# Two batch items in one context product, over block-diagonal turned probabilities

**Trace summary.** How to read it: one execution, slowest core, us unless ns; L and a number is a source line. 1 busy time by engine, 2 the same in 40 slices (tenths; PEclk the granted TensorE clock), 3 DMA queues, 4 the chain that set the end, 5 groups by cost and what they waited for, 6 DMA issues and landing times.

```text
span 982.8 us, 21494 instructions
## 1 busy us (share of the span) xinstructions
PE 944.6 (96%) x8321; PEld 795.7 (81%) x8321; DVE 592.1 (60%) x974; ACT 462.5 (47%) x1026; POOL 411.8 (42%) x572
## 2 busy tenths in 40 slices
PE   6999999989999999999999999999999999999998
PEld 4777777966788888988897888998888888678776
DVE  5899986767544433344356433344426766999883
ACT  4677874237643333333334333333342434576565
POOL 2143346875365333333246343342422862344231
PEclk9999999999999999999999999999999999999999
DMA  9100000310011110111101110111100100000000
GB/s 298 37 23 2 2 2 22 116 54 2 1 55 50 54 50 25 37 54 48 54 7 55 50 54 21 42 49 48 54 22 18 41 14 1 1 2 6 13 6 23
DMA packets 24147, 37.15 MB, mean 38 GB/s; under 512 B 4432, under 2 KB 16528, under 8 KB 23824
## 3 DMA queue, kind: packets, MB, share of 16 engines
q1 hardware_dynamic: 24080, 36.23, 11.9%
HBM read 35.17 MB, written 1.05 MB: 37 GB/s over the span
## 4 chain that ended last, share of the span: by engine, by line
PE 74%; DVE 12%; ACT 5%; issue 4%; POOL 4%; DMA 0%; DVEq 0%; ACTq 0%; POOLq 0%
PE ps L1292 18%; PE ps L790 13%; PE ps L1309 9%; PE ps L1351 6%; PE ps L1948 5%; PE ps L890 4%; PE ps L1327 4%; PE ps L1337 2%; DVE sb L2476 2%; DVE sb L656 1%; PE ps L270 1%; DVE sb L650 1%; PE ps L2026 1%; PE ps L421 1%; PE ps L2112 1%
## 5 line engine op out<-in xcount | busy, mean ns | idle before, releaser
L837 POOL TENSOR_TENSOR sb<-sb 128x256 fp32r<-128x256 f32 (+1 forms) x128 | 102.5, 801 | 278.0 <-DMA sb<-in_heads_a 144.9
L1292 PE MATMUL ps<-sb 128*128 128x512 f32 x768 | 187.7, 396 | 1.0 <-issue 1.0
L1292 PEld LDWEIGHTS ps<-sb 128*128 128x128 f32 x768 | 139.5, 188 | 33.0 <-ACT sb L1425 3.1
L790 PE MATMUL ps<-sb 128*128 128x256 f32 x1152 | 148.4, 286 | 0.0
L790 PEld LDWEIGHTS ps<-sb 128*128 128x128 f32 x1152 | 141.4, 191 | 2.1 <-issue 0.2
L839 POOL TENSOR_TENSOR sb<-sb 128x256 fp32r<-128x256 f32 (+1 forms) x128 | 115.8, 905 | 10.0
L1522 DVE SCALAR_TENSOR_TENSOR sb<-ps,sb 128x512 fp32r<-128x512 f32 x64 | 45.1, 747 | 95.6 <-ACT sb L1458 95.5
L1309 PE MATMUL ps<-sb 128*128 128x256 f32 x768 | 99.2, 285 | 0.4 <-DVE sb L1490 0.4
L1502 DVE TENSOR_REDUCE sb<-ps 128x8 f32<-128x520 f32 x32 | 22.4, 700 | 126.6 <-PE ps L1327 126.6
L1309 PEld LDWEIGHTS ps<-sb 128*128 128x128 f32 x768 | 95.0, 191 | 3.0 <-issue 0.9
L1425 ACT ACTIVATE sb<-ps,sb 128x512 f32<-128x512 f32 x64 | 43.8, 685 | 107.9 <-PE ps L1292 107.8
(11 more groups left out here) (221 smaller groups left out, 1668.2 us busy)
## 6 DMA issues: line engine op xcount, KB each, us to landing
sb<-in_heads_a SPq DMA_DIRECT2D x32, 386.0 KB, 3.0
sb<-in_heads_c SPq DMA_DIRECT2D x16, 256.0 KB, 3.6
sb<-in_heads_b SPq DMA_DIRECT2D x32, 128.0 KB, 3.1
sb<-in_mlp_a SPq DMA_DIRECT2D x16, 128.5 KB, 2.1
sb<-in_mlp_b SPq DMA_DIRECT2D x16, 128.0 KB, 2.1
sb<-in_w_r SPq DMA_DIRECT2D x1, 2048.0 KB, 7.5
sb<-in_encT SPq DMA_DIRECT2D x1, 1024.0 KB, 6.2
sb<-in_ctx SPq DMA_DIRECT2D x1, 1024.0 KB, 8.1
```

Of the source, the lines that this page charges most:

```text
L790: last = pe.matmul(m.acc(t), lhsT[x], rhs[w], start=opens and n == 0, stop=False, skip_group_check=True)
L837: pool.tensor_tensor(high, src, one, ALU.mult).then_inc(*G.did(name + "_high", u))
L1292: last = pe.matmul(m.ps[u][:, c, :], m.w_parts[u][w][:, (KD * q + k) * P:(KD * q + k + 1) * P], rows[x][:, k, c * 512:(c + 1) * 512], star ...
```

**Starting point.**

| | us |
|---|---|
| median of 3 runs | 982.72 (981.23 to 985.28) |
| span of the profiled execution | 982.8 |
| TensorE (PE) busy | 944.6 |
| context products, L1351, busy | 64.1 |
| ScalarE (ACT) busy | 462.5 |
| VectorE (DVE) busy | 592.1 |
| GpSimd (POOL) busy | 411.8 |

**Task.**

```python
qh = (q_in @ wq + bq).reshape(b, q_len, H, K)
kh = (kv_in @ wk + bk).reshape(b, t, H, K)
vh = (kv_in @ wv + bv).reshape(b, t, H, K)
kh = jnp.concatenate([kh, jnp.broadcast_to(bias_k, (b, 1, H, K))], axis=1)
vh = jnp.concatenate([vh, jnp.broadcast_to(bias_v, (b, 1, H, K))], axis=1)
logits = jnp.einsum('bhqk,bthk->bhqt', qh, kh) / scale
weights = jax.nn.softmax(logits, axis=-1)
ctx = jnp.einsum('bhqt,bthk->bqhk', weights, vh).reshape(b, q_len, H * K)
return ctx @ wo + bo
```

**Patch.** The turned probabilities are copied into a block-diagonal layout: for each pair of tiles j and item b a block of 128 x 128 whose upper left and lower right quarters are filled and whose other quarters are zero. GpSimd writes the zeros once, after the first layer's attention, and the tiles move to a place of their own. The copy is now two instructions of 64 partitions each. One context product then takes 128 rows of values and 128 columns. The context's result, its eviction and the output products go by halves of the eight tiles (c = tile // 4) in place of even and odd tiles, and the context signals each half.

```diff
--- before.py
+++ after.py
@@ -63,7 +63,7 @@
     "heads1_v scalar": [],
     "heads1_v vector": ["v0", "v1"],
     "heads1_v gpsimd": ["row"],
-    "heads1 tensor": ["scores", "pT", "ctx"],
+    "heads1 tensor": ["scores", "pT", "ctx0", "ctx1"],
     "heads1 scalar": ["exp", "pT", "ctx0", "ctx1"],
     "heads1 vector": ["max", "shifted", "sum", "rc", "p", "ctx_low0", "ctx_low1"],
     "heads1 gpsimd": ["w_high", "w", "wv_high", "wv"],
@@ -83,7 +83,7 @@
     "heads2_v scalar": [],
     "heads2_v vector": ["v0", "v1"],
     "heads2_v gpsimd": ["row"],
-    "heads2 tensor": ["scores", "pT", "ctx"],
+    "heads2 tensor": ["scores", "pT", "ctx0", "ctx1"],
     "heads2 scalar": ["exp", "pT", "ctx0", "ctx1"],
     "heads2 vector": ["max", "shifted", "sum", "rc", "p", "ctx_low0", "ctx_low1"],
     "heads2 gpsimd": ["w_high", "w", "wv_high", "wv"],
@@ -1344,24 +1344,23 @@
         for sem, value in free:
             pe.wait_ge(sem, value)
         for j in range(TILES // 2):
-            pe.wait_ge(*hd.v.vec.at(f"v{j % 2}", j // 2, r))
+            c = j // 2
+            pe.wait_ge(*hd.v.vec.at(f"v{j % 2}", c, r))
+            rows = m.ctx_ps(u, c)[:, 2 * (j % 2):2 * (j % 2) + 2, :].rearrange("p o (b q) -> p o b q", b=2)
             for b in range(2):
-                for o in range(2):
-                    half = slice(o * S, (o + 1) * S)
-                    last = pe.matmul(m.ps[1 - u][:, o, j * P + b * S:j * P + (b + 1) * S],
-                                     m.v[j // 2][half, 2 * (j % 2) + b, u, :], m.pT[u][half, j, b * S:(b + 1) * S],
-                                     start=True, stop=True)
-        last.then_inc(*hd.main.pe.did("ctx", u))
+                last = pe.matmul(rows[:, :, b, :], m.v[c][:, 2 * (j % 2) + b, u, :], m.pT[u][:, j, b, :, :], start=True,
+                                 stop=True)
+            if j % 2:
+                last.then_inc(*hd.main.pe.did(f"ctx{c}", u))
 
     def out(u, r, first, half=None):
 
 
         if half != 1:
             pe.wait_ge(*hd.out.pool.at("wb", u, r))
-        for o in range(2):
-            if half != 1:
-                pe.wait_ge(*V.at(f"ctx_low{o}", u, r))
-            for t in range(o, TILES, 2) if half is None else range(4 * half + o, 4 * half + 4, 2):
+        for c in range(2) if half is None else (half,):
+            pe.wait_ge(*V.at(f"ctx_low{c}", u, r))
+            for t in range(4 * c, 4 * c + 4):
                 last = into_acc(pe, m, t, [x[u][:, t, :] for x in m.cT_parts], [x[:, :] for x in m.wb_parts[u]],
                                 first and u == 0)
         if half != 0:
@@ -1446,17 +1445,22 @@
         act.wait_ge(*V.at("shifted", u, r))
         act.activation(m.p[u][:, :, :], m.p[u][:, :, :], ACT.Exp, scale=HD2 ** -0.5).then_inc(*A.did("exp", u))
 
-    def turn(u, bank, r):
+    def turn(u, bank, r, first):
         act.wait_ge(*T.at("pT", u, r))
-        act.activation(m.pT[u][:, :, :], m.ps[0][:, bank, :], ACT.Copy).then_inc(*A.did("pT", u))
+        if first:
+            act.wait_ge(m.s_zero, 4)
+        for o in range(2):
+            half = slice(o * S, (o + 1) * S)
+            last = act.activation(m.pT[u][half, :, :, o, :].rearrange("p j b q -> p (j b) q"),
+                                  m.ps[0][half, bank, :].rearrange("p (n q) -> p n q", q=S), ACT.Copy)
+        last.then_inc(*A.did("pT", u))
 
     def context(u, r):
-        act.wait_ge(*T.at("ctx", u, r))
-
         act.wait_ge(*hd.qk.act.at("cols", u, r))
-        for o in range(2):
-            act.activation(m.ctx_high(u, o), m.ctx_ps(u, o), ACT.Identity, bias=m.bv[u][:, :])\
-                .then_inc(*A.did(f"ctx{o}", u))
+        for c in range(2):
+            act.wait_ge(*T.at(f"ctx{c}", u, r))
+            act.activation(m.ctx_high(u, c), m.ctx_ps(u, c), ACT.Identity, bias=m.bv[u][:, :])\
+                .then_inc(*A.did(f"ctx{c}", u))
 
     def enter():
         queries(0, 0, True)
@@ -1468,12 +1472,12 @@
         if not first:
             head_key_rows(act, hd, m, 1, 1, r)
         queries(1, r, first)
-        turn(0, 0, r)
+        turn(0, 0, r, first)
         exp(1, r)
         if more:
             head_key_rows(act, hd, m, 0, 0, r + 1)
         context(0, r)
-        turn(1, 1, r)
+        turn(1, 1, r, first)
         context(1, r)
         if more:
             head_key_rows(act, hd, m, 0, 1, r + 1)
@@ -2792,14 +2796,15 @@
         m.g = cuts([B * S], at)
         at = [0]
         m.mnm, m.mlT, m.mo = cuts([2 * D], at), cuts([2, P], at), cuts([D], at)
-        m.p1, m.p1T = cuts([4, D], [3088]), cuts([2, 2 * D], [5400])
+        m.p1, m.p1T = cuts([4, D], [3088]), cuts([2, 2 * D], [4112])
         m.cn = lambda t: m.hT[:, :, t * P:(t + 1) * P]
         m.mn_ps, m.ml_ps, m.s_ps = m.ps[0][:, 0, :], m.ps[0][:, 1, :], m.ps[0][:, 2:4, :]
         m.pT_ps, m.mo_ps, m.n_ps = m.ps[1][:, 0:2, :], m.ps[1][:, 2, :], m.ps[1][:, 3, :]
         at = [0]
         m.qT, m.kT, m.v = cuts([B * S], at), cuts([TILES // 2, 2, 2, T2], at), cuts([4, STREAMS, P], at)
-        m.p, m.pT = cuts([TILES, T2], at), cuts([TILES // 2, P], at)
-        m.pn = cuts([TILES, S], at)
+        m.p, m.pn = cuts([TILES, T2], at), cuts([TILES, S], at)
+        at = [5136]
+        m.pT = cuts([TILES // 2, 2, 2, S], at)
         m.bias_rows, m.v_row = cut(0, at, [2, 2 * P]), cut(0, at, [2 * P])
         at = [0]
 
@@ -2841,9 +2846,8 @@
         m.key_bank = lambda i: m.ps[1][:, 0, :] if i in APART else m.c1
         m.receive_bank = lambda i: m.ps[1][:, 1, :] if i in LONE else m.c1
         m.pair_of = lambda n: n // 2 % 2 * 4 + n // 4 * 2 + n % 2
-        by_parity = lambda x, o: x[:, :, :].rearrange("p (j o) q -> p j o q", o=2)[:, :, o, :]
-        m.ctx_high, m.ctx_low = (lambda u, o, i=i: by_parity(m.cT_parts[i][u], o) for i in range(2))
-        m.ctx_ps = lambda u, o: m.ps[1 - u][:, o, :].rearrange("p (j q) -> p j q", q=P)
+        m.ctx_high, m.ctx_low = (lambda u, c, i=i: m.cT_parts[i][u][:, 4 * c:4 * c + 4, :] for i in range(2))
+        m.ctx_ps = lambda u, c: m.ps[1 - u][:, c, :].rearrange("p (t q) -> p t q", q=P)
         m.col = lambda name, k=0: m.colbuf[:, COL[name] + k:COL[name] + k + 1]
         m.cols = lambda name: m.colbuf[:, COL[name]:COL[name] + dict(COLS)[name]]
         m.row = lambda name: m.rowbuf[:, ROWS.index(name), :]
@@ -2948,6 +2952,9 @@
                 last.then_inc(m.s_zero, 1)
                 pool.wait_ge(m.s_zero, 2 + o)
             attn0_gpsimd(pool, ph["mlp0"], m)
+            for x in m.pT:
+                last = pool.memset(x[:, :, :, :, :], 0.0)
+            last.then_inc(m.s_zero, 1)
             mlp0_gpsimd(pool, ph["mlp0"], m)
             inorm_gpsimd(pool, heads[1], m, free[1])
             heads_rest_gpsimd(pool, heads[1], m, 4, 0,
```

**Outcome.** The kernel needs nearly the same time, 0.42% less.

The changed kernel took 980.12 us (median of 6 runs, 978.38 to 980.74) beside 984.05 us for the kernel before (6 runs, 981.23 to 987.69): a ratio of 0.9958, 95% interval 0.9941 to 0.9975, so 4 us less. The profiled executions span 978.3 us and 982.8 us.

What follows compares the result with a forecast made beforehand. TensorE was taken to set the pace in the two head attentions. Contexts save 9.0 us, against 1.2 us for copies and perhaps 1 us for clearing: net 7 us less, 976 us, 8 in 10 between 970 and 982.

Steps and rivals of the forecast that it cites:

- The bound on TensorE: In the two head attentions TensorE sets the pace, its waits almost nothing; a saving counts only if it shortens its stream.
- The term of the contexts: Context products on TensorE: 16 whole-array passes replace 32 half-height ones, saving about 0.28 us a context, 9.0 us over 32.
- The switch: TensorE's change into half-height tiles for each context, taken as the 0.19 us left over and gone after the change.
- the 24 values products: TensorE's products just ahead of each context, priced at 2.86 us from 0.119 us each for the same kind of product.
- the new passes: Context passes of 128 columns on the whole array, put at 0.115 us each, 1.84 us for 16.
- The copies: ScalarE's 0.60 us copy becomes two of about that each; hidden in middle rounds, 1.2 us in all from first rounds.
- The clearing: GpSimd's clearing of two areas before the first MLP may cost 1 us.
- The rival: No real switch cost, passes at 0.125 us add 2 us, clearing and copies 4 us: 989 us; slower by over 0.5%: 0.09.

**Why the prediction was right in direction and short on the costs.**

The forecast was 976 us, 7 us less, in a range of 970 to 982 us. Measured was 980.12 us beside 984.05 us: 0.42% less, right in direction and inside the range, but of the forecast size only a bit over half, and 0.42% lies within half a per cent of the kernel before, where the forecast had called more than half a per cent the likeliest.

**The main cause.** The gain comes from having half as many passes through TensorE. Before, a context was 32 half-height passes, which cost 0.060 us each (1.93 us) because neighbours, which took the two halves of the array and two banks of PSUM in turn, overlap; run one half after the other, and so one bank after the other, they cost 0.103 us each, and the kernel took 1048.22 us. A whole-array pass costs 0.106 us with 128 columns and 0.109 us with 64, so 16 of them (1.70 us) are cheaper than 32 overlapping halves, and 32 of them are far dearer: whole-array products of 64 columns gave 1029.95 us. Why a whole-array pass of 64 columns costs as much as one of 128, no run here shows. With about 0.1 us saved ahead of each context where the tiles were switched, a round is 0.63 us shorter, and 32 contexts bring 10.1 us. With the old products put back and the rest of the change kept, the kernel took 988.80 us, 0.39% above the kernel before.

**The bound on TensorE.** The prediction said that only TensorE's own stream counts in the two attentions. In the rounds after the first that holds: each is 0.64 us shorter, what its two contexts save. In the first round of each attention VectorE and ScalarE end up on the path, 2.3 us and 1.8 us in all.

**The term of the contexts.** It was forecast at 0.28 us each, 9.0 us in all, and measured 0.32 us each, 10.1 us. The sum was near in part by luck, as two errors ran against each other. The switch was put at 0.19 us and is 0.10 us ahead of the context: the 24 values products ahead of it were priced at 2.86 us without a switch, from the pace of another group, and take 2.95 us where a whole-array context follows; the new passes were put at 0.115 us, from back-to-back passes in the last layer, and took 0.106 us. The prediction held the switch to be most of the gain and took the pace of the old passes as given. The runs show that pace to be an overlap of two passes, each of which costs as much as a whole-array one (0.103 and 0.106 us) when it runs without the other.

**The copies.** Forecast 1.2 us, one more 0.60 us copy in the first round of each attention; measured 1.8 us of waits, since the first copy of the round also delayed the keys' products (0.3 us each). With one copy the waits vanished and the span fell by 1.6 us.

**The clearing.** Forecast 1 us, a figure with no row behind it; measured 1.77 us: GpSimd's 1.84 us stood almost whole in front of weights that TensorE needed next. Put at the start of the program it cost TensorE 1.37 us more of waiting there, so no place tried here is free.

**The missing term.** The prediction put at nothing what VectorE and GpSimd do to each other. In the changed kernel's trace VectorE's first scaling of the probabilities in each attention began 0.01 to 0.03 us after GpSimd's split of weights and took 1.8 us instead of 0.69 us, and TensorE waited 2.3 us for it; another such meeting between the attentions probably cost the 0.5 us lost there. With GpSimd made to wait for the first scaling, the scaling took 0.69 us again and TensorE's wait for it was gone, though 1.6 us of waits for GpSimd's split took its place (978.98 us). This is the step that failed: no path from VectorE's scaling to TensorE was in the sum, though the two engines started 0.3 us or less apart there in every trace in which GpSimd was free to start, and the one that starts second is held up. Later rounds have the same meetings in both kernels, at no cost to TensorE.

Whether the change brings this about is open. Of three traces with the changed products and GpSimd free to start, the changed kernel and the one with one copy had both first scalings held up, the one with the clearing moved had one of the two. The traces of the kernel before, with the old products put back, and with whole-array products of 64 columns had none, but that with the half-height products reordered had one. In the first attention no context has run yet at that point, and the kernel with the old products put back had done the same work up to it and was spared, with VectorE 0.13 us ahead. There it turned on small shifts in time, and part of the 2.3 us may be the luck of one execution.

**The rival.** The strongest way to the other side said that the switch is no real cost and the rest is seen in full, 989 us. The longer copies and the clearing came to 3.6 us, near its 4 us, but the passes gained 0.23 us a context where it had them lose 0.07 us.

**What to carry to other kernels.**

Price a product by the passes it makes and by what its neighbours can overlap with: alternating half-height products were two for the price of 1.17, so widening them to the whole array pays only if it halves their number. When a saving lies in a steady loop, look apart at the rounds that enter it, where nothing hides a longer copy. And two instructions of VectorE and GpSimd that overlap in time, each reading two tensors in SBUF, are a term of their own where TensorE waits for one of them: the second to start is held up, VectorE's here until 0.54 us after GpSimd's had ended. An instruction moved out of the way is not thereby free: look at who stands behind it in its new place, and compare the granted clocks before a gain is put down to the move.

**What the runs showed of the hardware beyond that.**

A float32 pass on the whole array took 0.109 us with 64 columns and 0.106 us with 128 columns, so the second 64 columns were free of charge here.

Half-height passes took 0.103 us on one half of the rows and into one bank of PSUM, 0.060 us in turn on both halves and into two banks. Running them one half at a time also came with a lower clock: the mean granted clock of that run was 0.974, against 0.995, with 0.68 in a stretch of 4.8 us, between the levels of 1.2 and 2.4 GHz, ahead of which and in which TensorE was busy throughout.

A copy from PSUM of 64 partitions by 512 took 0.589 us on ScalarE, one of 128 partitions 0.597 us: halving the partitions saved nothing.
